# Kept rows of a top-k attention: fetched by indirect DMA from found indices instead of picked by one-hot products

### What is the reference?

```python
q = split_heads(x @ q_w + q_b)
q_norm = jnp.sum(q * q, axis=-1)
_, top_idx = jax.lax.top_k(q_norm, k_top)          # k_top = 150 of 750
mask = jnp.zeros((B, H, L), bool).at[bi, hi, top_idx].set(True)
q = q * mask[..., None]
scores = jnp.einsum('bhld,bhmd->bhlm', q, k) * scale
probs = jax.nn.softmax(scores, axis=-1)
attn = jnp.einsum('bhlm,bhmd->bhld', probs, v)     # a row that is not kept gets the mean of v
```

### What was edited?

- The search keeps the indices of the maxima (one max_index pass more per round) instead of the ranks; they are turned by three TensorE transposes, put in order in five small VectorE operations, and stay in SBUF. The rank steps, the rank scratch in DRAM and its loads fall away.
- GpSimd issues 12 indirect DMAs per clip, each fetching 100 rows of x (512 bytes a row), in place of the 48 comparisons.
- TensorE turns the 12 fetched tiles (100x128) and projects them, one product of 300 columns for each pair of heads; the values alone are still projected for all tokens (128 columns where queries and values took 256).
- The one-hots for the spread are made from the indices: 12 VectorE comparisons of a float iota of 750 per clip in place of 3 over 3000 bf16 elements. The first four stand ahead of `block_queries` in VectorE's order.
- The order of the parts within a turn is changed on PE, ACT and DVE.

```diff
 # search, VectorE (prologue; the late half alike)
-                for i in range(FULL):
+                def index(i):
+                    dve.wait_ge(s_m[0], i + 1)
+                    dve.max_index(found[:, 8 * i:8 * i + 8], top8[:, :], work[:, :]).then_inc(s_f[0], 1)
+                for i in range(ROUNDS):
                     find(i)
-                    remove(i)
-                ... rank steps: is_lt, tensor_tensor_scan, mult, copy to bf16
+                    index(i)
+                    if i < ROUNDS - 1:
+                        remove(i)
+                dve.wait_ge(s_f[0], ROUNDS)
+                join_found(dve, found[:, :], found2[:, :], s_k[0])
+                dve.wait_ge(s_t, 1)
+                place_found(dve, 0, 0, s_i[0], s_tc)
 # GpSimd
-                for c in range(NL):
-                    for h in range(H):
-                        last = pool.tensor_scalar(pick[:, c, KTOP * h:KTOP * h + KTOP], kept_iota[0:LC, :],
-                                                  place[:, c, h:h + 1], None, ALU.is_equal)
-                    last.then_inc(sA["pick_ready"], 1)
+                for j in range(NP):
+                    for m in range(NM):
+                        pool.indirect_dma_start(out=xk[:, j, m, :], out_offset=None, in_=x_rows,
+                                                in_offset=bass.IndirectOffsetOnAxis(ap=now_u[:, m, j:j + 1], axis=0),
+                                                bounds_check=B * L - 1, oob_is_err=False).then_inc(sA["kept_loaded"], 16)
 # TensorE
+            def kept_rows(a, half):
+                ...
+                for k in range(2):
+                    for m in range(NM):
+                        last = pe.transpose(ps[:, k, QC * m:QC * m + QC], xk[:, 2 * half + k, m, :], ident[0:QC, 0:QC])
+                last.then_inc(sA["kept_turned"], 1)
-                    last = pe.matmul(ps[0:LC, c // 2, 256 * (c % 2):256 * (c % 2) + 256],
-                                     flat[:, LC * c:LC * c + LC], wqv[:, :], start=True, stop=True)
+                    last = pe.matmul(ps[0:LC, 2 + c // 4, 128 * (c % 4):128 * (c % 4) + 128],
+                                     flat[:, LC * c:LC * c + LC], wv, start=True, stop=True)
+            def queries(a):
+                ...
+                for j in range(NP):
+                    last = pe.matmul(ps[32 * j:32 * j + 32, 0, 0:PQ], wq[:, 32 * j:32 * j + 32], xk_t[:, j, :],
+                                     start=True, stop=True, skip_group_check=True)
-            def gather(a):
-                for c in range(NL):
-                    pe.wait_ge(sA["pick_ready"], NL * a + c + 1 if later(a) else NL)
-                    for j in range(NP):
-                        last = pe.matmul(ps[32 * j:32 * j + 32, 0, 0:PQ], qtok[:, c, 32 * j:32 * j + 32],
-                                         pick[:, c, PQ * j:PQ * j + PQ], start=(c == 0), stop=(c == NL - 1),
-                                         skip_group_check=True)
 # spread one-hots, VectorE
-                dve.tensor_scalar(flat, flat, place_of[0:QC, m:m + 1], None, ALU.is_equal)\
-                   .then_inc(sA["spread_ready"], 1)
+                for j in range(NP):
+                    last = dve.tensor_scalar(spread[:, m, j, :], tok_iota[:, :], now_f[:, m, j:j + 1], None, ALU.is_equal)
+                last.then_inc(sA["spread_ready"], 1)
 # order at the start of a turn, TensorE
+                if A: kept_rows(a, 0)
                 if C: c_center(c, 0)
                 if A: keys(a)
-                if A: queries_values(a)
+                if A: kept_rows(a, 1)
+                if Bb: center1(b)
+                if A: queries(a)
                 if C: c_variance(c, 0)
-                if Bb: center1(b)
                 if A: mean_out(a)
-                if A: gather(a)
+                if A: values(a)
                 if Bb: variance(b, 1)
                 if A: scores(a, 0)
 # and later in it, TensorE
-                if Bb: narrow(b, 0)
                 if A: scores(a, 5)
-                if C: gram(c)
-                if Bb: narrow(b, 1)
+                if Bb: narrow(b, 0)
+                if Bb: narrow(b, 1)
                 if A: max_rows(a)
+                if C: gram(c)
                 if A: turned_scores(a, 0)
-                if Bb: variance(b, 2)
                 if C: turn_scaled(c)
                 if A: turned_scores(a, 1)
                 if C: scan_sum(c)
+                if Bb: variance(b, 2)
 # order at the start of a turn, VectorE
-                if A: means(a); copy_values(a)
-                if A: mean_out(a)
-                if A and more: copy_places(a + 1)
-                if C: c_normed(c)
-                if C: block_in(c)
-                if A: block_queries(a)
-                if A: spread_kept(a, 0)
+                if A: know_places(a)
+                if A and more: know_rows(a + 1)
+                if A: spread_kept(a, 0)
+                if A: means(a)
+                if A: mean_out(a)
+                if A: block_queries(a)
+                if C: block_in(c)
+                if A: copy_values(a)
+                if C: c_normed(c)
                 if A: row_max(a, 0)
```

More of the change, by code:

```diff
@@ L26 @@
 NQ = H * KTOP
+ROUNDS = -(-KTOP // 8)
 PQ = 2 * KTOP
@@ L54 @@
 N_EMPTY = N_FIRST + 2
[L55 removed]
+N_CONST = N_EMPTY + 1 + 1 + 2 + 2 + 4 * 3 + 4 + 2 + 6
 def later(count):
@@ L183, in build @@
         work = pro_sb("p_work", [128, L])
[L184 to L187, removed]
+        found = pro_sb("p_found", [128, 8 * ROUNDS], U32)
+        found2 = pro_sb("p_found2", [128, KTOP + KTOP - QC])
         top8 = pro_sb("p_top8", [128, 8])
@@ L203, in build @@
         s_r = [sem(f"p_max_removed{g}") for g in range(RG)]
[L204 to L208, removed]
+        s_f = [sem(f"p_index_found{g}") for g in range(RG)]
+        s_k = [sem(f"p_indices_joined{g}") for g in range(RG)]
+        s_t = sem("p_indices_turned")
+        s_i = [sem(f"p_index_step{g}") for g in range(RG)]
+        s_tc = sem("p_indices_ready")
         s_a = sem("neg_a_step")
@@ L211, in build, with join_found, place_found @@
         n_w = [0]
-        FULL = KTOP // 8
         GC = B // RG
         order = [GC * g + 4 * q + s for g in range(RG) for s in range(GC // 4) for q in range(4)]
+        def join_found(dve, ids, joined, done):
+            dve.tensor_copy(joined[:, 0:KTOP], ids[:, 0:KTOP]).then_inc(done, 1)
+            dve.tensor_copy(joined[:, KTOP:2 * KTOP - QC], ids[:, 0:KTOP - QC]).then_inc(done, 1)
+        def place_found(dve, g, bank, step, done):
+            n = GC * NP
+            at = slice(n * g, n * g + n)
+            turned = ps[0:QC, bank, 0:NM * 128].rearrange("p (m q s) -> p m q s", m=NM, s=2)
+            dve.tensor_copy(ids_f[:, 0, at], turned[:, 0, :, 0]).then_inc(step, 1)
+            dve.tensor_copy(ids_f[:, 2, at], turned[:, 2, :, 1]).then_inc(step, 1)
+            dve.tensor_scalar(ids_f[:, 1, at], turned[:, 1, :, 0], half_mask[0:QC, 1, 0, 0:1], None, ALU.mult).then_inc(step, 1)
+            dve.wait_ge(step, 3)
+            dve.scalar_tensor_tensor(out=ids_f[:, 1, at], in0=turned[:, 1, :, 1], scalar=half_mask[0:QC, 1, 0, 1:2],
+                                     in1=ids_f[:, 1, at], op0=ALU.mult, op1=ALU.add).then_inc(step, 1)
+            dve.wait_ge(step, 4)
+            base = clip_base[:, GC * g:GC * g + GC, :].rearrange("p b j -> p (b j)")
+            dve.tensor_tensor(ids_u[:, :, at], ids_f[:, :, at], base[:, None, :].broadcast_to([QC, NM, n]), ALU.add)\
+               .then_inc(done, 1)
         with nc.Block() as block:
@@ L284, in _ @@
                 made(pool.tensor_tensor(center[:, :], ident[:, :], mean[:, :], ALU.subtract))
-                made(pool.iota(kept_iota[:, :], pattern=[[1, KTOP]], base=1, channel_multiplier=0,
+                made(pool.iota(tok_iota[:, :], pattern=[[1, L]], base=0, channel_multiplier=0,
                                allow_small_or_imprecise_dtypes=True))
-                made(pool.iota(place_of[:, :], pattern=[[QC, NM]], base=1, channel_multiplier=1,
+                made(pool.iota(clip_base[:, :, :], pattern=[[L, B], [0, NP]], base=0, channel_multiplier=0,
                                allow_small_or_imprecise_dtypes=True))
[L291 to L294, removed]
                 for i in range(4):
@@ L487, in find @@
                     dve.max(top8[:, :], work[:, :]).then_inc(s_m[0], 1)
+                def index(i):
+                    dve.wait_ge(s_m[0], i + 1)
+                    dve.max_index(found[:, 8 * i:8 * i + 8], top8[:, :], work[:, :]).then_inc(s_f[0], 1)
                 def remove(i):
-                    dve.wait_ge(s_m[0], i + 1)
                     dve.match_replace(work[:, :], top8[:, :], work[:, :], -1.0).then_inc(s_r[0], 1)
-                for i in range(FULL):
+                for i in range(ROUNDS):
                     find(i)
-                    remove(i)
[L496 to L508, removed]
+                    index(i)
```

(101 more changed lines are left out.)

172 lines of the change are left out of this document (70 added, 102 removed).

### What does the profiler show before the change?

The page is one execution under the profiler, slowest core; times in us unless marked ns, Lnnn a source line. Parts: engine busy times, 40 slices in busy tenths (PEclk is TensorE's granted clock), DMA queues, the critical chain, the costliest instruction groups (busy, mean ns, idle before and its releaser), DMA issues.

```text
span 2567.5 us, 46758 instructions
## 1 busy us (share of the span) xinstructions
PE 2234.4 (87%) x16830; PEld 1285.4 (50%) x16830; DVE 1726.3 (67%) x3462; ACT 1250.2 (49%) x1850; POOL 1622.5 (63%) x1834
## 2 busy tenths in 40 slices
PE   8757899999999999999999999999999999996863
PEld 5424545555555555545555555555555555554542
DVE  1675677667777776777776667777767777765563
ACT  6312554555555545555555545555555455554420
POOL 2155676666666667776666666677777666640767
PEclk9868999999999999999999999999999999998987
DMA  9204511111111101111111111101111111112542
GB/s 218 61 21 139 163 44 44 43 43 43 43 43 43 30 18 38 42 42 42 42 41 41 41 41 40 32 26 26 32 38 38 38 38 38 38 33 47 116 99 55
DMA packets 139156, 134.72 MB, mean 52 GB/s; under 512 B 16829, under 2 KB 133929, under 8 KB 137190
## 3 DMA queue, kind: packets, MB, share of 16 engines
q1 hardware_dynamic: 123494, 123.43, 19.0%
q0 software_dynamic: 15616, 10.69, 1.7%
HBM read 100.91 MB, written 42.07 MB: 56 GB/s over the span
## 4 chain that ended last, share of the span: by engine, by line
PE 62%; DVE 14%; ACT 12%; issue 4%; POOL 1%; DMA 1%; DVEq 0%; POOLq 0%; ACTq 0%; SPq 0%
PE ps L998 6%; DVE nmax L1590 6%; PE ps L926 5%; PE ps L1013 5%; PE ps L1007 5%; PE ps L914 4%; PE ps L879 4%; PE ps L980 4%; PE ps L945 4%; PE ps L861 3%; PE ps L894 3%; PE ps L989 2%; ACT ff L1319 2%; PE ps L996 2%; PE ps L955 2%
## 5 line engine op out<-in xcount | busy, mean ns | idle before, releaser
L768 POOL TENSOR_SCALAR pick<-kept_iota,place 125x150 f32<-125x150 f32 x1488 | 1324.8, 909 | 81.6 <-PE ps L879 81.6
L798 POOL DMA_INDIRECT slots<-rows,slot x90 | 109.6, 1218 | 618.2 <-DVE slot L1867 545.0
L1590 DVE TENSOR_REDUCE nmax<-ps 100x4 f32<-100x1500 f32 x192 | 328.9, 1713 | 30.3 <-PE ps L894 26.8
L1279 ACT ACTIVATE probt<-ps 125x1200 f32<-125x1200 f32 x192 | 224.7, 1170 | 89.3 <-PE ps L917 87.8
L989 PE MATMUL ps<-cen,f1w 128*128 128x375 f32 x512 | 195.6, 505 | 24.6 <-DVE cen L1654 22.5
L894 PE MATMUL ps<-kt,bq 32*100 32x375 f32 x1536 | 175.0, 525 | 39.3 <-DVE nmax L1590 38.6
L914 PE MATMUL ps<-bq,kt 32*125 32x300 f32 x1536 | 160.8, 490 | 43.1 <-ACT probt L1279 24.5
L1319 ACT ACTIVATE ff<-ps,vec 128x750 f32<-128x750 f32 x128 | 112.9, 882 | 148.0 <-PE ps L989 147.9
L827 POOL DMA_INDIRECT out<-pick,xc x128 | 130.2, 1017 | 72.7 <-issue 36.7
L998 PE MATMUL ps<-ff,f2c 128*128 128x375 f32 x512 | 171.7, 477 | 0.0
L989 PEld LDWEIGHTS ps<-cen,f1w 128*128 128x128 f32 x512 | 91.1, 193 | 122.1 <-DVE cen L1654 42.3
(11 more groups left out here) (312 smaller groups left out, 4504.6 us busy)
## 6 DMA issues: line engine op xcount, KB each, us to landing
spread<-place_scratch SPq DMA_DIRECT2D x64, 585.9 KB
spread<-place_scratch SPq DMA_DIRECT2D x64, 293.0 KB
slots<-empty SPq DMA_DIRECT2D x8, 1950.0 KB, 21.2
probt<-slots SPq DMA_DIRECT2D x16, 975.0 KB
p_xin<-in_x SPq DMA_DIRECT2D x32, 336.0 KB
xin<-in_x SPq DMA_DIRECT2D x32, 336.0 KB
out<-rows SPq DMA_DIRECT2D x32, 187.5 KB
out<-pick,xc POOLq DMA_INDIRECT x128, 3.0
```

The lines of the kernel that those rows point to most:

```text
L768: last = pool.tensor_scalar(pick[:, c, KTOP * h:KTOP * h + KTOP], kept_iota[0:LC, :], place[:, c, h:h + 1], None, ALU.is_equal)
L1279: act.activation(probt[:, c, :, :], ps[0:LC, 0:NP, 0:PQ], ACT.Exp).then_inc(sA["prob_ready"], 1)
L1590: dve.tensor_reduce(nmax[:, n, m, :], ps[0:QC, 0:NP, 0:LH], AX.X, ALU.max, negate=True)\
```

### How fast was the old version?

| what | value |
|---|---|
| time, median of 3 runs | 2564.14 us (2558.99 to 2566.06) |
| profiled execution: own time, span | 2569.2 us, 2567.5 us |
| busy share of the span: PE, DVE, ACT, POOL | 87%, 67%, 49%, 63% |
| mean granted TensorE clock | 0.954 of full speed |
| picking one-hots on POOL (L768) | 1324.8 us in 1488 pieces of 909 ns |
| gather products on PE (L879) | 105.3 us |
| one-hots for the spread on DVE (L1611), one of three per clip | 1.01 us in the loop |

### What happened to the run time?

The edit cost 2.6% of the run time.

| | before | changed |
|---|---|---|
| median | 2565.10 us (2558.99 to 2567.87, 4 runs) | 2630.35 us (2627.88 to 2632.07, 4 runs) |
| profiled execution: own time, span | 2569.2, 2567.5 us | 2627.88, 2625.8 us |
| mean granted TensorE clock | 0.954 | 0.915 |

The ratio is 1.0257 (95% interval 1.0236 to 1.0277). The forecast was 2508 us, faster.

What follows compares the result with a forecast made beforehand. TensorE was taken to bound the kernel, busy 62.55 of a turn's 68.57 us. 2564 us less 75 for the loop turns plus 18 for search and fetches gave 2507; predicted 2508 us, range 2468 to 2553.

Steps and rivals of the forecast that it cites:

- the comparisons that leave GpSimd give nothing of themselves: Loop turn: 48 comparisons leave GpSimd, which holds 1% of the chain; 12 replacing DMAs, some 18 us, hide.
- TensorE's work ahead of the first scores shrinks by 2.2 us: Turn's start: gather products (3.2 us) and half of 2.75 us go; transposes (1.6) and projections (0.8) come.
- the filled wait at the turn's start: Transposes that depend only on fetched rows fill TensorE's wait at the turn's start, 0.3 us more gained.
- So 2.5 us fall away in each of 30 turns, 75 us: Loop: the gain at the turn's start, 2.5 us, counted in each of 30 turns, 75 us.
- Four one-hots ahead of the kept queries cost nothing: VectorE, ahead of the kept queries: 2.2 us, about as long as TensorE needs for keys and transposes; nothing counted.
- Search, first fetch and the late search cost 18 us: Outside the steady turns: 5 us for the search before the loop, 6 first fetch, about 7 late search.
- The prologue: Before the loop: 19 index passes add 18 us to the search, 13 us of slack leave 5 us.
- the first fetch: First clip's fetch, hidden behind nothing, costs 6 us more than its picking did.
- the late search: The late search's index passes cost about 7 us in turns 0 and 1.
- The way to a slower kernel: VectorE's one-hots and extra work between row maxima set the pace: 1.5 us a turn, about 2625 us; slower 0.10.

Runs made afterwards that it cites:

- only the late part of the order: Changed kernel with the scan's gram products, the second norm's variance (TensorE) and ScalarE's squares for it put back where they stood: 2567.05 us, ratio 0.9994.

### Why was the prediction wrong?

**The main cause.** The change is two changes. Fetching the kept rows makes the kernel faster; the new order of the parts behind the first scores, on TensorE and ScalarE, makes it slower by more. With that order put back, the changed kernel took 2490.0 us against 2567.8 for the kernel before, 78 us less (the new order at the start of a turn and VectorE's are in it, and belong to these 78 us). With the new order behind the first scores alone, the kernel before took 2721.3 us, 153 us more. Both together took 2630.4 us: the new order costs the changed kernel 140 us. Most of that is TensorE's clock: nine unread products a turn, put where TensorE idled, took the changed kernel from 2630.4 to 2533.9 us. Of the 6.0 us between a changed turn (71.7) and one with the old order at full clock (65.7), 4.5 us go in the turns that the filling holds at full clock (67.14), though TensorE does 1.9 us more in them, and at most 1.5 us is the order by its own waits.

**How the clock falls.** In the changed kernel TensorE waits 1.14 us for VectorE ahead of the transposes of the scan's rows, because the variance products that used to stand there were moved behind the scan's sums. In the 2 us around this wait it is busy 0.86 us, and right behind it the granted clock is 0.50 for over 6 us; it falls again ahead of the products with the values. In a turn of 71.69 us the clock is 0.93 in the mean, and TensorE is busy 3.26 us longer on the same instructions than in a turn of 68.43 us. The wait is not the whole of it: in the first two of 29 turns the clock stays at 1.00 behind the same wait, and with the wait filled (1.41 us busy of 2) it stayed up in 22 turns and fell in 7. The falls looked at come behind idle places, and filling three of them took most of the loss away; which of them has a fall behind it in a given turn was not settled. The Trainium skill, in "TensorE: Matmul & The Clock Gate", section "A second HAM failure mode: psum-queue depth-cycling", tells of a kernel in which TensorE idled shortly and often between groups of products, so that its clock went back and forth between half and full, at a cost in throughput. This case's trace agrees, with 1.14 us of idle time ahead of the fall and 3.26 us a turn as a price.

**Point by point.**

- *TensorE bounds the turn, and the comparisons that leave GpSimd give nothing of themselves.* Held: GpSimd's busy share fell from 63% to 30%, and its share of the chain stayed at 1%.
- *TensorE's work ahead of the first scores shrinks by 2.2 us, 2.5 with the filled wait at the turn's start.* Held and more: from the product of the heads to the first scores 10.4 us instead of 13.7. The transposes took 1.36 us (forecast 1.6), the projections 0.71 (0.8). With the order behind the first scores left as it was, a turn at full clock is 2.9 us shorter (65.7 against 68.57), and the time, 2490.0 us, lies in the range that was forecast for the whole change.
- *So 2.5 us fall away in each of 30 turns, 75 us.* This is the step that failed. It let the gain at the start stand for the turn and gave the new order of TensorE and ScalarE behind the first scores no price, nor the clock; they cost 140 us. The diff shows TensorE's moves, and the kernel before showed the price of a fall: three of its seven turns take 70.2 to 71.8 us instead of 68.57, at a clock of 0.95 to 0.98. The one turn that carried the sum had a clock of 1.00. In the 29 turns from the third clip's row maxima on, the change lost 38.9 us where 73 were to be gained.
- *Four one-hots ahead of the kept queries cost nothing.* Nearly so: they take 2.36 us on VectorE while TensorE transposes and centers, and TensorE's one wait for VectorE before the first scores is 0.43 us, for a small result that VectorE makes behind them. The run with six of the eight later one-hots left out (2633.4 us, no less than with all) says nothing of these four, but it shows that the later ones do not set the pace.
- *Search, first fetch and the late search cost 18 us.* The sum came near, in part by luck: 13.3 us at the third clip's row maxima. The prologue cost 3.9 us (forecast 5), the first fetch 9.5 (forecast 6: 31.3 us from the indices to the blocked queries where 21.7 were needed), and the late search 5.4 in the first turn (forecast 7 in two turns). With 1.9 us more at the first scores that made 20.7 us at the first row maxima. The next two turns gave 7.5 us back, which the 18 us did not count, and 6.2 us were lost behind the loop, which nothing in the sum stands for.
- *The way to a slower kernel: VectorE's one-hots become the pace, at 2625 us.* The time came near by chance. The mechanism is refuted: without six of the twelve one-hots the kernel is no faster, and with all twelve and the old order it is the fastest.

**What is left open.** With unread products in both kernels the change with its own order is worth 3.8 us (2533.9 against 2537.6), because the filled changed kernel still loses clock in 20 of 29 turns; turn by turn at full clock it is 1.5 us shorter (67.15 against 68.66). Putting back only the late part of the order gave 2567.1 us, with a new wait of 1.93 us on ScalarE's squares in it; so the share of the middle part is not known apart. Its mechanism can be seen: a ScalarE table load of 1.28 us stands ahead of the gates there, TensorE waits 1.8 us for them, and with only the late part put back the clock fell behind that wait in 14 of 29 turns. Nor is it known why the clock stays up behind some idle places and falls behind the same ones a turn later: behind that wait of 1.93 us it fell in 12 of 29 turns.

### What carries over to other kernels?

Price a turn by what TensorE does in all of it, and read the granted clock of several turns, not of one: if some turns are longer at the same instruction counts, the kernel stands at an edge, and moving a product out of a wait can cost more in clock than the wait itself. When a diff changes an algorithm and an order, put a price on each; here they were worth -78 and +140 us, and the algorithm with the old order would have been the better kernel. To see whether a long turn is the clock's doing, put unread products into a bank that TensorE owns at that moment, ahead of the wait: more work that takes less time proves it.

### What did the runs show that was not expected?

- A turn settles on a length: the changed kernel's turns are 71.7 us from 724 us on, to within 0.05 us, and with 3 us less of VectorE's work a turn is the same. What breaks it here is work in TensorE's idle time, or the old order. Why a turn settles so was not shown.
- VectorE is faster without GpSimd's comparisons beside it: the joining of row maxima takes 0.17 us where it took 0.24, and several operations of 128x375 with two inputs take 0.55 us instead of 0.61. The kernel before shows it by itself: at its last clip, with GpSimd idle, the joining takes 0.17 us.

```profile
2252.35 0.24 DVE L1596 TENSOR_TENSOR nlow<-nmax 100x12 f32<-100x12 f32 x1
2320.39 0.17 DVE L1596 TENSOR_TENSOR nlow<-nmax 100x12 f32<-100x12 f32 x1
```

  A turn's VectorE time grew by 1.85 us (49.57 to 51.42) where the one-hots alone added 3.6; this is part of the reason, and small copies that fell away are another. So an engine that nobody waits for can still slow another one.
- The first 12 fetches of 100 rows are issued by 127.64 us, and the transposes start at 134.42: 6.8 us from the last issue to use.
